# Residual additions of two layer norms moved from VectorE into PSUM by identity products

## The edit

The tile `r` and the two additions that wrote it are gone. TensorE multiplies the identity by the residual rows (`x_res` or `x1`) into the bank in which the product is summed. VectorE's statistics and ScalarE's normalisation read that bank, and the normalisation, not the addition, now counts the bank as read. TensorE's transposes of the normalised rows wait for that count. The load of the next `x_res` waits for the same count as before, which now comes from the normalisation.

```diff
-        r = sb("r", [P, 2, NP, D])
...
-                def rows_times(bank, lhsT, weights, bias):
+                def rows_times(bank, lhsT, weights, bias, residual=None):
                     mm(bank, ones_b[:, 0:P], brows[:, bias:bias + D].unsqueeze(1).to_broadcast([SSP, NP, D]),
                        start=True, stop=False, skip_group_check=True)
+                    if residual is not None:
+                        rows_of(bank, residual)
...
+                def rows_of(bank, src, first=False):
+
+                    mm(bank, ident[:, :], src.rearrange("p i d -> p (i d)"), start=first, stop=False,
+                       skip_group_check=True)
...
                     if kind == "outp":
                         bank = job(name)
+                        pe.wait_ge(xres_loaded, k * 16)
+                        rows_of(bank, x_res[:, :, :], True)
                         wait_read("y1")
...
-                                          start=c == 0, stop=c == NH2 - 1)
+                                          start=False, stop=c == NH2 - 1, skip_group_check=True)
...
-                        pe.wait_ge(x1_ready, k)
+
+                        wait_read("outp")
                         transposes(bank, x1[:, nxt, :, :])
...
-                        rows_times(bank, attT, wT[:, 3, :], CH)
+                        rows_times(bank, attT, wT[:, 3, :], CH, x1[:, par, :, :])
...
-                        pe.wait_ge(x2_ready, k - 1)
+
+                        wait_read("wo")
                         transposes(bank, x2)
...
-                        normalise(0, k - 1, r[:, 0, :, :], x1[:, nxt, :, :], x1_ready)
+                        normalise(0, k - 1, rows(work("outp")), x1[:, nxt, :, :], bank_read[bank_of("outp", k)])
...
-                        normalise(1, k - 2, r[:, 1, :, :], x2, x2_ready)
+                        normalise(1, k - 2, rows(work("wo")), x2, bank_read[bank_of("wo", k)])
...
                 def first_norm():
-                    src = work("outp")
-                    dve.wait_ge(xres_loaded, k * 16)
-                    V.tensor_tensor(r[:, 0, :, :], rows(src), x_res[:, :, :],
-                                    ALU.add).then_inc(bank_read[bank_of("outp", k)], 1)
-                    dve.wait_ge(bank_read[bank_of("outp", k)], read("outp", k))
-                    statistics(0, r[:, 0, :, :])
+                    statistics(0, rows(work("outp")))
 
                 def second_norm():
-                    src = work("wo")
-                    V.tensor_tensor(r[:, 1, :, :], rows(src), x1[:, par, :, :],
-                                    ALU.add).then_inc(bank_read[bank_of("wo", k)], 1)
-                    dve.wait_ge(bank_read[bank_of("wo", k)], read("wo", k))
-                    statistics(1, r[:, 1, :, :])
+                    statistics(1, rows(work("wo")))
```

More of the change, by code:

```diff
@@ L256, in decoder_layer @@
         pr_ready = sem("pr_ready")
-        x1_ready, x2_ready, o_ready = sem("x1_ready"), sem("x2_ready"), sem("o_ready")
+        o_ready = sem("o_ready")
         dve_step = sem("dve_step")
@@ L686, in work, with rows @@
                     return ps[:, bank_of(name, k), :]
+                def rows(bank):
+                    return bank.rearrange("p (i d) -> p i d", i=NP)
                 def copy(name, dst, func=ACT.Copy, **kw):
```

## What the kernel has to compute

```python
def _layernorm(x, axis=-1, eps=1e-05):
    m = jnp.mean(x, axis=axis, keepdims=True)
    v = jnp.var(x, axis=axis, keepdims=True)
    return (x - m) / jnp.sqrt(v + eps)

x = _layernorm(x + _L0_attn_ref(x, ...), axis=-1)     # ends in  y @ W_out
x = _layernorm(x + _L0_xattn_ref(x, ctx_1024, ...))   # ends in  out @ Wo.T + bo
x = _layernorm(x + _L0_ffn_ref(x, ...), axis=-1)
```

## The kernel as it stood

| | |
|---|---|
| time, median of 3 | 1211.76 us (1211.44 to 1215.53) |
| the profiled execution: time, span | 1211.91 us, 1210.1 us |
| VectorE (DVE) busy | 1088.8 us, 90% |
| GpSimd (POOL) busy | 997.8 us, 82% |
| TensorE (PE) busy | 943.0 us, 78% |
| ScalarE (ACT) busy | 786.6 us, 65% |
| VectorE's waits, 200 to 1100 us, for TensorE's `outp` | 5.8 us in 12 |
| the same, for GpSimd's scan inputs | 5.6 us in 8 |
| the same, for ScalarE's tanh | 7.4 us in 5 |

### Its profile

How to read it: one execution, slowest core, us unless ns; L and a number is a source line. 1 busy time by engine, 2 the same in 40 slices (tenths; PEclk the granted TensorE clock), 3 DMA queues, 4 the chain that set the end, 5 groups by cost and what they waited for, 6 DMA issues and landing times. The chain is left out here.

```text
span 1210.1 us, 18891 instructions
## 1 busy us (share of the span) xinstructions
PE 943.0 (78%) x6380; PEld 455.3 (38%) x6380; DVE 1088.8 (90%) x1530; ACT 786.6 (65%) x1307; POOL 997.8 (82%) x636
## 2 busy tenths in 40 slices
PE   4466688787878888797879878887887878777783
PEld 2212234344433444343434434443443344333342
DVE  3487899999999999999999999999999999999962
ACT  2454666758576675857677676767767685765643
POOL 2589798997979799797989889797989979798912
PEclk9778799888888989888998979889998888988897
DMA  4646564453646545464655535465653535465000
GB/s 98 139 107 155 117 150 123 101 122 83 142 116 159 123 104 127 98 135 100 160 122 133 121 93 127 92 161 119 154 125 100 123 83 136 116 150 121 1 18 19
DMA packets 124882, 138.38 MB, mean 114 GB/s; under 512 B 34449, under 2 KB 68722, under 8 KB 124786
## 3 DMA queue, kind: packets, MB, share of 16 engines
q1 hardware_dynamic: 124786, 137.17, 48.2%
HBM read 110.89 MB, written 22.02 MB: 110 GB/s over the span
## 5 line engine op out<-in xcount | busy, mean ns | idle before, releaser
L1208 POOL TENSOR_TENSOR dbu<-u_rep,b_rep 128x1024 f32<-128x1024 f32 x256 | 600.0, 2361 | 37.7 <-DMA u_rep<-u_rows 32.0
L1023 DVE TENSOR_TENSOR_SCAN st<-ps,dbu 128x512 f32<-128x512 f32 x512 | 594.2, 1205 | 23.1 <-POOL dbu L1208 19.4
L701 ACT ACTIVATE ps<-dt_rep,a_rep 128x504 f32<-128x504 f32 x512 | 343.2, 682 | 183.9 <-DVE st L1023 180.0
L1218 POOL TENSOR_TENSOR st<-st,c_rep 128x1024 f32<-128x1024 f32 x96 | 226.7, 2361 | 33.1 <-DVE st L1023 33.1
L512 PE MATMUL ps<-st,ysel 128*32 128x512 f32 x1024 | 165.3, 724 | 93.4 <-DVE st L1030 72.1
L1030 DVE TENSOR_TENSOR st<-st,ps 128x1024 f32<-128x1024 f32 x160 | 194.5, 1215 | 4.4 <-PE ps L631 2.6
L534 PE MATMUL ps<-xTp,w_conv 128*128 128x512 f32 x256 | 139.9, 676 | 0.0
L715 ACT ACTIVATE pr<-pr 128x1024 f32<-128x1024 f32 x64 | 67.5, 1055 | 95.5 <-DVE pr L999 95.5
L482 PE MATMUL ps<-ident,pr 128*128 128x128 f32 x512 | 83.6, 317 | 49.3 <-ACT pr L715 49.3
L631 PE MATMUL ps<-ssp,selc 96*128 96x512 f32 x160 | 85.9, 619 | 34.1 <-DVE st L1030 34.1
L482 PEld LDWEIGHTS ps<-ident,pr 128*128 128x128 f32 x512 | 68.4, 164 | 96.4 <-issue 95.6
(11 more groups left out here) (126 smaller groups left out, 1292.9 us busy)
## 6 DMA issues: line engine op xcount, KB each, us to landing
dt_rep<-dt_rows SPq DMA_DIRECT2D x128, 256.0 KB, 4.7
u_rep<-u_rows SPq DMA_DIRECT2D x128, 256.0 KB, 7.8
b_rep<-bc_rows SPq DMA_DIRECT2D x256, 64.0 KB, 4.5
c_rep<-bc_rows SPq DMA_DIRECT2D x192, 64.0 KB, 7.3
dt_rows<-dt SPq DMA_DIRECT2D x32, 256.0 KB, 2.3
u_rows<-u SPq DMA_DIRECT2D x32, 256.0 KB, 2.0
x_in<-in_x_dram SPq DMA_DIRECT2D x16, 256.0 KB, 4.3
ctx_in<-in_ctx_dram SPq DMA_DIRECT2D x16, 256.0 KB, 3.1
```

The costliest lines, as they stand in the source:

```text
L701: A(batches(da[:, c, :])[:, :, 1:], batches(dt_rep[:, first + c, :])[:, :, 1:], ACT.Exp, scale=a_rep[:, first + c, q:q + 1]).then_inc(exp_ ...
L1023: V.tensor_tensor_scan(st[:, states(k, n), c * R:(c + 1) * R], da[:, c, :], dbu[:, (k * STEPS + n) % NDB, c * R:(c + 1) * R], 0.0, ALU.mul ...
L1208: Q.tensor_tensor(dbu[:, (group * STEPS + n) % NDB, :].rearrange("p (c r) -> p c r", c=2), u_rep[:, first:first + 2, :], b_rep[:, q, :].un ...
L1218: Q.tensor_tensor(both, both, c_rep[:, use % 2, :].unsqueeze(1).to_broadcast([P, 2, R]), ALU.mult).then_inc(cs_pool, 1)
```

## A guess before measuring

The prediction took VectorE to bound the kernel. A second-norm gain of some 10 us less a first-norm loss of 6 us made about 4 us, raised to 7 us for existing waits: 1205 us, range 1191 to 1216 us.

## Timing with the edit

Change in run time: -1.3%.

| | before | changed |
|---|---|---|
| median | 1212.68 us (1211.44 to 1215.53, 4 runs) | 1197.44 us (1193.34 to 1203.09, 4 runs) |
| ratio, 95% interval | | 0.9874 [0.9828, 0.9921] |
| profiled execution: time, span | 1211.91 us, 1210.1 us | 1193.34 us, 1191.6 us |

The change saves 1.3%, some 15 us. The profiled execution of the changed kernel is its fastest, so its span is 18.5 us shorter than the one before.

A forecast was written before the change was run, and what follows sets the result against it.

The forecast's parts named there:

- VectorE sets the pace and loses 22 to 23 us: VectorE, busy 1088.8 of 1210.1 us, loses 32 residual additions: 22 us, with the hand-over perhaps 23 us.
- Statistics cost 0.1 us more per norm when they read a bank: VectorE's statistics in both norms, now reading a bank, take an estimated 0.1 us more per norm, about 3 us.
- The first norm gains nothing: First norm: identity product delays output product by 1.0 us against an addition of 0.7 us; 6 us lost over sixteen groups.
- The loss from that wait would be a net loss: First norm: waiting for the delayed output product outweighs the removed addition, by 0.4 us per group with the bank reads.
- part of the delay may fall into waits that exist: First norm's delay may partly fall into existing waits, so 7 us was taken off where the sum was about 4 us.
- The second norm gains some 10 us: Second norm: 1.0 us more of TensorE work just fits before VectorE comes, saving 0.6 us per group, some 10 us.
- Holding the bank until the normalisation ends: Second norm: TensorE's next product into the bank starts about 2.5 us later, absorbed by its 4.04 us idle for VectorE.
- The slow case of 1222 us: Held bank delays first half's output sum and VectorE's gating 1 us per group, plus first norm's loss; slower: chance 0.15.
- The prediction's 7 us: Total gain forecast for the whole kernel, taken off the time before to give 1205 us; faster had chance 0.52.

## Review

### Why the prediction was right in direction and half as large as the gain

The main cause of the measured 15 us is the removal of VectorE's 32 additions. VectorE sets the pace, its busy time fell by 21.1 us, and its idle time rose by only 2.6 us in the profiled executions. Putting additions of the same size back into the changed kernel, with nothing else touched, took it from 0.987 to 1.023 of the time before. Leaving the identity products out of the changed kernel, and with them the residual, kept the gain, at 0.984; adding them to the kernel before, with its additions kept, made it slower, 1.018. So the identity products do not bring the gain. TensorE's mean granted clock rose with the change, from 0.878 to 0.908, but VectorE's idle time did not fall, so the gain did not come through shorter waits.

What the additions cost depended on the products beside them. Without identity products the span was 1210.1 us with the additions and 1187.5 us without, 22.6 us, about their busy time. With the products it was 1228.1 us (kernel before) or 1235.3 us (additions put back) with the additions and 1191.6 us without, 36.5 or 43.7 us.

Point by point:

- **VectorE sets the pace and loses 22 to 23 us: right.** Measured 21.1 us of busy time.
- **Statistics cost 0.1 us more per norm when they read a bank, 3 us in all: too much.** The median of one went from 277 to 281 ns, and four together took 0.87 to 0.88 us in place of 0.87 us; all of them took 28.2 us in place of 27.9 us.
- **The first norm gains nothing, since the identity product delays the output product by a whole 1.0 us and VectorE waits 1.5 us where it waited 0.5 us: this is the step that failed.** It charged some 16 us of waiting to the sixteen groups; in the changed kernel VectorE waited 6.0 us for that product in all, less than the 7.0 us of before, and all its idle time grew by 2.6 us. The identity product did take 1.02 us, but in nine of the thirteen groups between the pipeline's start and end the granted clock was 1.00 in this stretch. The convolution products ahead of it took 1.88 us there, and 2.67 us in a group of the kernel before; the output product 1.95 us, and 2.86 us in that group. In the four other groups, at the lower clock, VectorE waited 1.20 to 1.44 us, close to what was predicted. The prediction took durations from one group before, in part at the lower clock, and counted on that clock staying where it was. The wait was in part moved: in the nine groups the lower clock came later, and VectorE waited 1.42 to 1.48 us for ScalarE's tanh of the gate, which five groups had done before; that wait grew from 9.5 to 14.3 us in all.
- **The loss from that wait would be a net loss: also wrong where the wait does occur.** With the first norm alone changed, VectorE waited 22.8 us for the output product where it had waited 7.0 us, so the wait grew by the 16 us that were charged, and the kernel still came out at 0.996. VectorE's busy time fell by 12.7 us, and it waited 2.3 us for the gate's tanh in place of 9.5 us. The prediction said that part of the delay may fall into waits that exist, and set 3 us for it. In this kernel the lower clock fell ahead of the output product in all thirteen groups and ahead of the gate in none. That the longer wait brought this about is not shown: with the additions put back into the changed kernel, twelve of the thirteen groups had both waits.
- **The second norm gains some 10 us, as its product, `wo`, is still done when VectorE comes: right.** Changed alone it gave 0.9925, 9 us.
- **Holding the bank until the normalisation ends is absorbed by TensorE's idle time: right.** In one group TensorE waited 0.94 us for the normalisation before its next product into that bank and still 1.40 us for VectorE afterwards; its waits for VectorE before the sums over the states fell from 53.9 to 19.6 us over twelve groups. The slow case of 1222 us, in which this wait reaches VectorE's gating, did not occur: VectorE waited 0.3 us for the gating's input in all.

The prediction's 7 us and the measured 15 us differ mainly by the first norm: 6 us of loss were charged to it, and alone it gave 5 us of gain. The two norms' gains, 5 and 9 us, add up to nearly the whole. The forecast's direction rested on the second norm, and that part held; the first norm's gain it did not foresee.

What stays open is why the lower clock left the stretch before the output product. TensorE sat idle for 2.54 us before the convolution products in a group of the kernel before and for 2.42 us in one of the changed kernel, and the clock fell in the first and not in the second. It fell there in all thirteen groups with the first norm alone changed and with the products added to the kernel before, in twelve with the additions put back, in eight with the second norm alone changed, and in three without the products. What moves it was not isolated. What went with it at the gate is plain: over all seven traces, thirteen groups each, VectorE waited 1.41 to 1.48 us for the gate's tanh in each of the 52 groups in which the lower clock came among TensorE's products ahead of it, and not at all in the other 39. The Trainium skill, page "TensorE: Matmul & The Clock Gate", section "HAM oscillation — how this bites in real kernels", tells of a matmul kernel whose waits between pieces of work send the clock down, so that the next piece starts at the lower rate; the trace of the changed kernel agrees for the group in which 3.19 us of idle time preceded a granted 0.63, and the group with 2.42 us of idle time and 1.00 shows that such a wait does not always do it.

### What to carry to other kernels

On the engine that sets the pace, an instruction of 0.69 us that another engine could do was worth most of its time where its replacement brought no wait (9 us of gain for 11.5 us of busy time, the second norm), and under half where it did (5 us for 12.7 us, the first). Set the price of the replacement from several groups and at both levels of TensorE's clock: here the same convolution products took 1.88 us or 2.90 us, and the wait behind them came with the longer time. Look for a wait that has gone at the next places where the pacing engine depends on TensorE, before counting it as saved. And do not price an instruction by one experiment that puts it back: 22 us of additions cost 44 us of span beside the identity products and 22.6 us without them.

### What the runs showed of the hardware

- VectorE's statistics of 128x128 elements took 281 ns from a PSUM bank and 277 ns from the tile `r` in SBUF.
- ScalarE's normalisation of 128x128 elements became faster when it read the bank: 454 ns in place of 479 ns. The Trainium skill, page "VectorE: DVE Perf Modes", section "The TRN2 errata — SBUF-src ops pay a fixed extra latency per instruction", puts ScalarE's fixed cost at 172 cycles from PSUM against 224 from SBUF, which by its 1.2 GHz is an estimated 43 ns less; the trace agrees in direction, with 25 ns. The same table puts VectorE's fixed cost at 120 cycles from PSUM and 58 from SBUF, by its 0.96 GHz an estimated 65 ns more, and for these statistics the measured 4 ns decide.
- The identity product of 512 columns took 1.02 us at a granted clock of 1.00, 1.75 us at 0.58 and 1.91 us at 0.52.
